# Transformer layer on one core: first layer norm in pairs and partly on VectorE, gate arithmetic on GpSimd, first weight codes loaded between two halves of the modulation, low weights awaited one product later

### What is the reference?

```python
mod = (silu(c) @ wmod).reshape(1, 6, 1, 512)
sa, ca, ga, sb, cb, gb = (mod[:, i] for i in range(6))
ga = (2 * (ga >= 0) - 1) * maximum(abs(ga), 0.25)      # gb in the same way
h = layernorm(x) * (1 + ca) + sa
q, k, v = (h @ ((codes - 8) * repeat(scales, 128)) for each of q, k, v)   # rotary positions on q and k
x = x + ga * (attention(q, k, v) @ dequantized(qw_o, scales_o))
h = layernorm(x) * (1 + cb) + sb
x = x + gb * (h @ W_base.T + b_base + top-2 mix of 8 LoRA experts of rank 16, times 2)
```

### What does the change do?

- First layer norm: variance and inverse deviation are computed for two tiles at a time on GpSimd. Tiles 0 to 3 are then applied by VectorE, as (x - mean) * inverse deviation in one operation, without a shift. Tiles 4 to 7 stay on ScalarE; their shift is computed on VectorE for two tiles at a time.
- The gates' sign and size, and the product of the gate with the output scales, move from VectorE (five operations) to GpSimd (six); VectorE's and ScalarE's first additions to the output wait for them.
- The loads of the first weights' codes and scales go between the second and the third piece of the modulation's first part.
- TensorE's first projections wait for the low part of the weights only ahead of the third product of a tile's first step; the first two need the high part alone.
- The scheduler's costs, arrival times and preferences have new values, so the order of tasks differs in the whole program.

```diff
-        work.add(*(("dve", 0.3) if n else ("pool", 0.45)), "variance", t, n, [("aggregate", t, n, 0)])
-        work.add("pool", 0.65, "deviation", t, n, [("variance", t, n, 0)])
-        work.add("act", 0.2, "shift", t, n, [("deviation", t, n, 0)])
-        work.add("act", 0.6, "normed", t, n, [("shift", t, n, 0)] + [("turn", 5, 5, 0)] * n)
+        if n:
+            work.add("dve", 0.3, "variance", t, n, [("aggregate", t, n, 0)])
+            work.add("pool", 0.65, "deviation", t, n, [("variance", t, n, 0)])
+            work.add("act", 0.33, "shift", t, n, [("deviation", t, n, 0)])
+            work.add("act", 0.72, "normed", t, n, [("shift", t, n, 0), ("turn", 5, 5, 0)])
+        elif i % 2:
+            work.add("pool", 0.28, "variance", t // 2, n, [("aggregate", t, n, 0)])
+            work.add("pool", 0.75, "deviation", t // 2, n, [("variance", t // 2, n, 0)])
+            if t >= ST // 2:
+                work.add("dve", 0.17, "shift", t // 2, n, [("deviation", t // 2, n, 0)])
+            for j in (t - 1, t):
+                if t < ST // 2:
+                    work.add("dve", 0.48, "normed", j, n, [("deviation", t // 2, n, 0)])
+                else:
+                    work.add("act", 0.75, "normed", j, n, [("shift", t // 2, n, 0)])
 
 
...
-X_ARRIVAL, MOD_ARRIVAL = (6.4, 7.9, 9.4, 10.9), 12.2
-CODES_ARRIVAL, ROPE_ARRIVAL, CONSTANTS = (17.2, 18.4, 22.2, 23.4, 24.6, 26.0), 21.0, 27.0
+X_ARRIVAL, MOD_ARRIVAL = (5.5, 6.9, 8.4, 9.9), (10.8, 12.1, 14.9, 16.2)
+CODES_ARRIVAL, ROPE_ARRIVAL, CONSTANTS = (14.0, 18.4, 22.2, 23.4, 24.6, 26.0), 21.0, 27.0
...
-    table.add("dve", 2.2, "gate_sign", 0, 0, [("columns", 2, KT - 1, 0)])
+    table.add("pool", 3.2, "gate_sign", 0, 0, [("columns", 2, KT - 1, 0)])
...
-NEAR, LATE, SETTLE = 0.45, 0.085, 26.4
-PREFERENCE, LEAD = 3.4, 31.9
...
+NEAR, LATE, SETTLE = 0.45, 0.085, 37.3
+PREFERENCE, LEAD = 5.7, 1
+FAVOUR = {"add": -8.2, "codes": 19.3, "codes_o": 17.8, "combine": 0.5, "ctx_low": 12.4, "first_part": 6.2, "high_o":
+          3.8, "low": 2.5, "low_o": 4.2, "out": 2.1, "output": -5.3, "project": -1.4, "rot_high": -6.9, "rot_low":
+          1.1, "rotate": -18, "scale_o": 1.4, "scores": -0.7, "turn": 1.6}
...
             for i in range(ST // 2):
                 x_pair(i)
             for c in range(KT):
+                if c == KT // 2:
+                    first_codes(0)
                 mod_piece(0, c)
-            first_codes(0)
             first_codes(1)
             sp.dma_start(cos_s[:, :], cos_t).then_inc(rope_loaded, 16)
...
-            def variance(t, n):
-
-                pool.wait_ge(ln_stats, ln(t, n))
-                pool.tensor_scalar(stats[:, t, 4:5], stats[:, t, 0:1], -1.0, 1.0, ALU.mult, ALU.mult).then_inc(ln_var, 1)
-                pool.tensor_scalar(stats[:, t, 2:3], stats[:, t, 1:2], EPS, 1.0, ALU.add, ALU.mult).then_inc(ln_var, 1)
+            def variance(i):
+
+                t = 2 * i
+                pool.wait_ge(ln_stats, ln(t + 1, 0))
+                pool.tensor_scalar(stats[:, pair(t), 2], stats[:, pair(t), 1], EPS, 1.0, ALU.add, ALU.mult).then_inc(ln_var, 1)
+                if t >= ST // 2:
+                    pool.tensor_scalar(stats[:, pair(t), 4], stats[:, pair(t), 0], -1.0, 1.0, ALU.mult, ALU.mult).then_inc(ln_var, 1)
 
             def deviation(t, n):
 
-                pool.wait_ge(ln_var, 2 * ln(t, n))
-                pool.tensor_tensor(stats[:, t, 3:4], stats[:, t, 2:3], small[:, 24:25], ALU.pow).then_inc(ln_rstd, 1)
+                if n:
+                    pool.wait_ge(ln_var, vars_of(POS[t], n))
+                    pool.tensor_tensor(stats[:, t, 3:4], stats[:, t, 2:3], small[:, 24:25], ALU.pow).then_inc(ln_rstd, 1)
+                else:
+                    pool.wait_ge(ln_var, vars_of(t, n))
+                    pool.tensor_tensor(stats[:, pair(2 * t), 3], stats[:, pair(2 * t), 2], small[:, 24:25].to_broadcast([P, 2]),
+                                       ALU.pow).then_inc(ln_rstd, 1)
+
+            def gate_sign():
+
+                gate_, sign, size = mod_col[:, 4:6, :].rearrange("p v c -> p (v c)"), small[:, 48:56], small[:, 56:64]
+                pool.wait_ge(mod_cols_done, columns_of(2, KT - 1))
+                pool.tensor_scalar(sign, gate_, 0.0, 2.0, ALU.is_ge, ALU.mult).then_inc(gate_chain, 1)
+                pool.wait_ge(gate_chain, 1)
+                pool.tensor_scalar(sign, sign, -1.0, 1.0, ALU.add, ALU.mult).then_inc(gate_chain, 1)
+                pool.wait_ge(gate_chain, 2)
+                pool.tensor_tensor(size, gate_, sign, ALU.mult).then_inc(gate_chain, 1)
+                pool.wait_ge(gate_chain, 3)
+                pool.tensor_scalar(size, size, 0.25, 1.0, ALU.max, ALU.mult).then_inc(gate_chain, 1)
+                pool.wait_ge(gate_chain, 4)
+                pool.tensor_tensor(gate_, size, sign, ALU.mult).then_inc(gate_chain, 1)
+                pool.wait_ge(gate_chain, 5)
+                pool.wait_ge(scale_o_loaded, 16)
+                pool.tensor_tensor(scale_o[:, :, :], scale_o[:, :, :],
+                                   mod_col[:, 4, :].unsqueeze(2).to_broadcast([P, KT, NKV * REP]), ALU.mult).then_inc(gate_chain, 1)
...
-            def shift(t, n):
-
-                act.wait_ge(ln_rstd, ln(t, n))
-                act.wait_ge(ln_var, 2 * ln(t, n))
+            def shift(t):
+
+                act.wait_ge(ln_rstd, deviations_of(POS[t], 1))
+                act.wait_ge(ln_var, vars_of(POS[t], 1))
                 act.activation(stats[:, t, 5:6], stats[:, t, 4:5], ACT.Copy, scale=stats[:, t, 3:4]).then_inc(ln_shift, 1)
 
             def normed(t, n):
 
-                act.wait_ge(ln_shift, ln(t, n))
+                act.wait_ge(ln_shift, shifts_of(place(t, n) if n else t // 2, n))
...
+            def shift(i):
+
+                t = 2 * i
+                dve.wait_ge(ln_rstd, deviations_of(i, 0))
+                dve.wait_ge(ln_var, vars_of(i, 0))
+                dve.tensor_tensor(stats[:, pair(t), 5], stats[:, pair(t), 4], stats[:, pair(t), 3], ALU.mult).then_inc(ln_shift, 1)
+
+            def normed(t):
+
+                dve.wait_ge(ln_rstd, deviations_of(t // 2, 0))
+                dve.tensor_scalar(x_in[:, t, :], x_in[:, t, :], stats[:, t, 0:1], stats[:, t, 3:4],
+                                  ALU.subtract, ALU.mult).then_inc(ln_normed_a, 1)
 
...
-            def gate_sign():
-
-                gate_, sign, size = mod_col[:, 4:6, :].rearrange("p v c -> p (v c)"), small[:, 48:56], small[:, 56:64]
-                dve.wait_ge(mod_cols_done, columns_of(2, KT - 1))
-                gate_link(dve.tensor_scalar(sign, gate_, 0.0, 2.0, ALU.is_ge, ALU.mult))
-                gate_link(dve.tensor_scalar(sign, sign, -1.0, None, ALU.add))
-                gate_link(dve.tensor_tensor(size, gate_, sign, ALU.mult))
-                gate_link(dve.scalar_tensor_tensor(gate_, size, 0.25, sign, ALU.max, ALU.mult))
-                dve.wait_ge(scale_o_loaded, 16)
-                gate_link(dve.tensor_tensor(scale_o[:, :, :], scale_o[:, :, :],
-                                            mod_col[:, 4, :].unsqueeze(2).to_broadcast([P, KT, NKV * REP]), ALU.mult))
 
...
-                pe.wait_ge(ln_normed, ln(t, 0))
+                pe.wait_ge(*((ln_normed_a, t + 1) if t < ST // 2 else (ln_normed, normed_by_act(t, 0))))
...
                 c, kt = u // KT, u % KT
                 if kt == 0:
                     free_bank(ring_place(0, "project", j, u))
-                    pe.wait_ge(*((w_first_lo_a, j + 1) if low_on_pool(j) else (w_first_lo_b, j - 1)))
+                    pe.wait_ge(w_first_hi, j + 1)
                 if j == 0:
                     pe.wait_ge((x_lo_done, h_lo_done)[c], kt + 1)
-                mm = product(project_at(0, j, KT * c), (w_hi[:, kt, j * HD:(j + 1) * HD], w_first_lo[kt // 2][:, kt % 2, j * HD:(j + 1) * HD]),
-                             (h_hi[:, kt, c * CH:(c + 1) * CH], h_lo[:, kt, c * CH:(c + 1) * CH]), kt == 0, kt == KT - 1)
+                dst, cols, tokens_ = project_at(0, j, KT * c), slice(j * HD, (j + 1) * HD), slice(c * CH, (c + 1) * CH)
+                pe.matmul(dst, w_hi[:, kt, cols], h_hi[:, kt, tokens_], start=kt == 0, stop=False)
+                pe.matmul(dst, w_hi[:, kt, cols], h_lo[:, kt, tokens_], start=False, stop=False)
+                if kt == 0:
+                    pe.wait_ge(*((w_first_lo_a, j + 1) if low_on_pool(j) else (w_first_lo_b, j - 1)))
+                mm = pe.matmul(dst, w_first_lo[kt // 2][:, kt % 2, cols], h_hi[:, kt, tokens_], start=False, stop=kt == KT - 1)
                 if kt == KT - 1:
                     mm.then_inc(slot_filled, 1)
 
```

More of the change, by code:

```diff
@@ L286, in program_tasks @@
     for c in range(KT):
-        table.add("dve", 1.9, "columns", 0, c, [("silu_copy", 0, 0, 0)], MOD_ARRIVAL + 1.3 * c)
+        table.add("dve", 1.6, "columns", 0, c, [("silu_copy", 0, 0, 0)], MOD_ARRIVAL[c])
         table.add("dve", 1.5, "columns", 2, c, [("silu_rows", 1, 0, 0), ("columns", 0, c, 0)], 28.0 + 1.3 * c)
@@ L294, in program_tasks @@
```

(59 more changed lines are left out.)

### What does the profiler show before the change?

How to read it: one execution, slowest core, us unless ns; L and a number is a source line. 1 busy time by engine, 2 the same in 40 slices (tenths; PEclk the granted TensorE clock), 3 DMA queues, 4 the chain that set the end, 5 groups by cost and what they waited for, 6 DMA issues and landing times.

```text
span 962.1 us, 17693 instructions
## 1 busy us (share of the span) xinstructions
PE 929.6 (97%) x5406; PEld 801.0 (83%) x5406; DVE 873.0 (91%) x2147; ACT 750.7 (78%) x1577; POOL 763.7 (79%) x745
## 2 busy tenths in 40 slices
PE   4988999999999999999999999999999999999998
PEld 3766888898888988898888988898888988997776
DVE  5997999999989999899989999999998999888874
ACT  6667898788977887788887897788878887788641
POOL 4877789767996889868996889878996799667830
PEclk9999999999999999999999999999999999999999
DMA  9331100101010010101010010101010002011002
GB/s 323 123 124 52 56 1 1 56 1 39 18 35 23 22 34 18 39 2 50 7 40 18 23 35 18 39 12 45 1 45 13 23 1 67 16 62 57 25 8 81
DMA packets 20879, 39.73 MB, mean 41 GB/s; under 512 B 3241, under 2 KB 6705, under 8 KB 20785
## 3 DMA queue, kind: packets, MB, share of 16 engines
q1 hardware_dynamic: 20784, 38.60, 12.5%
HBM read 36.50 MB, written 2.10 MB: 40 GB/s over the span
## 4 chain that ended last, share of the span: by engine, by line
PE 72%; POOL 11%; DVE 8%; issue 5%; ACT 3%; DMA 0%; POOLq 0%; SPq 0%; DVEq 0%; ACTq 0%
PE ring L1780 14%; PE bank L1816 10%; PE bank L1694 6%; PE bank L1696 6%; PE bank L1695 6%; PE ring L1800 5%; PE ring L1801 5%; PE ring L1802 5%; PE bank L1839 4%; PE bank L1840 4%; POOL acc L1063 3%; POOL prob L1070 3%; POOL w_hi L1042 1%; DVE proj_f L1479 1%; POOL proj_f L1029 1%
## 5 line engine op out<-in xcount | busy, mean ns | idle before, releaser
L1070 POOL TENSOR_SCALAR prob<-prob,inv_sum 128x1024 f32<-128x1024 f32 (+7 forms) x256 | 192.5, 760 | 98.0 <-DVE inv_sum L1504 95.8
L1251 ACT ACTIVATE prob<-prob,neg_max 128x1024 f32<-128x1024 f32 (+7 forms) x256 | 198.1, 778 | 60.3 <-DVE neg_max L1545 58.2
L1552 DVE TENSOR_TENSOR pt_lo<-bank,pt_hi 128x512 fp32r<-128x512 f32 x288 | 196.7, 683 | 19.2 <-ACT pt_hi L1123 18.5
L1123 ACT ACTIVATE pt_hi<-bank 128x512 fp32r<-128x512 f32 x288 | 171.7, 598 | 38.7 <-PE bank L1696 32.7
L1816 PE MATMUL bank<-ident,prob 128*128 128x128 f32 x1152 | 171.8, 273 | 3.0 <-DVE pt_lo L1552 2.4
L1816 PEld LDWEIGHTS bank<-ident,prob 128*128 128x128 f32 x1152 | 140.0, 140 | 31.7 <-DVE pt_lo L1552 5.6
L1780 PE MATMUL ring<-h_hi,w_hi 128*128 128x512 f32 x336 | 138.6, 412 | 2.6 <-POOL w_hi L1042 1.4
L1800 PE MATMUL ring<-k_hi,q_hi 128*128 128x512 f32 (+5 forms) x384 | 137.2, 357 | 4.0 <-DVE neg_max L1545 3.7
L1545 DVE CUSTOM_DVE_ANT_0 prob<-ring,mask 128x512 f32<-128x512 f32 (+5 forms) x256 | 135.2, 530 | 3.4 <-PE ring L1802 3.0
L1839 PE MATMUL bank<-ctx_hi,wo_codes 128*128 128x256 f32 x512 | 133.9, 288 | 3.5 <-ACT part_b L1285 3.0
L1780 PE MATMUL ring<-h_lo,w_hi 128*128 128x512 f32 x336 | 132.3, 394 | 0.0
(11 more groups left out here) (207 smaller groups left out, 2177.5 us busy)
## 6 DMA issues: line engine op xcount, KB each, us to landing
w_int<-in_qkv_w SPq DMA_DIRECT2D x28, 384.0 KB, 3.0
w_int<-in_o_w SPq DMA_DIRECT2D x32, 256.0 KB, 2.6
acc<-in_mod_t SPq DMA_DIRECT2D x12, 512.0 KB, 6.5
prob<-in_hid SPq DMA_DIRECT2D x4, 512.0 KB, 5.1
out_x<-acc SPq DMA_DIRECT2D x8, 256.0 KB, 2.0
prob<-in_first_s SPq DMA_DIRECT2D x5, 256.0 KB, 9.0
cos_s<-in_hid SPq DMA_DIRECT2D x4, 256.0 KB, 3.9
sin_s<-in_hid SPq DMA_DIRECT2D x4, 256.0 KB, 3.1
```

The lines of the kernel that those rows point to most:

```text
L1070: ins = pool.tensor_scalar(probs(t, g), probs(t, g), inv_sum[:, u:u + 1], 1.0, ALU.mult, ALU.mult)
L1123: act.activation(dst, src, ACT.Copy).then_inc(done, 1)
L1251: ins = act.activation(probs(t, h + i), probs(t, h + i), ACT.Exp, bias=neg_max[:, u:u + 1], scale=-1.0, accum_out=row_sum[:, u:u + 1])
L1552: dve.tensor_tensor(pt_lo[:, u, :], pt_ps[u][:, :], f32(pt_hi[:, u, :]), ALU.subtract).then_inc(pt_lo_done, 1)
```

### What were the times without the change?

| | |
|---|---|
| time, median of 3 | 964.18 us (963.58 to 965.98) |
| the profiled execution: its time, its span | 963.85 us, 962.1 us |
| TensorE (PE) busy | 929.6 us, 97% |
| VectorE (DVE) busy | 873.0 us, 91% |
| ScalarE (ACT) busy | 750.7 us, 78% |
| GpSimd (POOL) busy | 763.7 us, 79% |
| granted TensorE clock, mean of the span | 0.998 |

### Faster or slower?

New time over old: 1.0055, so slower.

The changed kernel takes 970.4 us (median of 6, 969.1 to 971.7) against 965.1 us for the kernel before on the same chip: ratio 1.0055, 95% interval 1.004 to 1.0069. It is slower by half a per cent where 958.5 us was forecast. The span of the profiled execution is 967.8 us, of which TensorE is busy 930.4 us, as long as before (929.6); VectorE 873.7, ScalarE 743.6, GpSimd 765.3 us; the mean granted clock is 0.991 (0.998 before).

The account below looks back on a forecast made before the run. The prediction took TensorE to bound the kernel, busy 929.6 of 962.1 us. From 964.2 us it took 2.2 us for start-up and 3.5 us for the gates, giving 958.5 us, range 955.3 to 962.3.

Parts of the forecast that it names:

- the term for the new order: From 80 to 920 us, where the scheduler's new values reorder the work: little expected, up to 2 us either way.
- The rival that the prediction named as the strongest: Over the eight groups: GpSimd's longer queue delays queries' low parts, new order costs TensorE some 5 us; 967 us; slower 0.08.
- The start-up step: Before the first projection: relieved ScalarE, earlier codes and a later wait for low weights win 2.2 us.
- The gate step: From 60 to 80 us: gates leave VectorE's queue, GpSimd gets them ahead of its rotary sums; wins 3.5 us.

### Why was the prediction wrong?

**The main cause.** The change came with new values for the scheduler, and these reorder the last attention group and the second layer so that TensorE stands still more often there. With only the last group's order put back to that of the kernel before, the changed kernel took 961.4 us instead of 970.4 and was faster than the kernel before (ratio 0.9948, 0.9932 to 0.9965). Those 9.0 us (10.3 by the two ratios) are more than the whole loss of 5.3 us.

**What failed: the term for the new order.** The prediction gave the reordering "up to 2 us either way", since TensorE idled only some 10 us in the 840 us from 80 to 920 us. That idle time bounds what a new order can win; it does not bound what one can lose. The gain was in fact larger than allowed: TensorE's idle time from 160 to 800 us fell from 5.1 to 1.0 us, and two kernels that differ only in the order of the middle took 965.8 and 961.4 us. The loss came in the last group, which the prediction did not look at: at the same amount of TensorE work, the changed kernel loses 21.1 us from 750 us of work to the last matmul, the kernel before 9.8 us. That a wait in the middle is filled with other groups' work, and that in the last group little is left to fill one, is a reading of the traces; no run shows it by itself. The rival that the prediction named as the strongest, about 5 us lost over the eight groups together, came to 967 us, the nearest of its numbers to the 970.4 measured, but by the wrong place: up to 750 us of work the groups together were faster, and TensorE's 2.8 us for GpSimd's low part of the queries stood there with the gates on either engine.

**One knot in the last group.** The timeline of the changed kernel shows it (start us, us, what, idle time before and what ended it):

```profile
893.04 1.28 POOL L1055 TENSOR_TENSOR proj_f<-proj_f 128x512 f32<-128x512 f32 x1
...
895.40 0.38 SPq L972 DMA_DIRECT2D prob<-in_spread_t  x1
...
898.07 1.26 POOL L1049 TENSOR_TENSOR prob<-prob,proj_f 128x512 f32<-128x512 f32 x1 [3.75 <-DMA prob<-in_spread_t]
...
899.29 1.26 POOL L1061 TENSOR_TENSOR prob<-prob,proj_f 128x512 f32<-128x512 f32 x1
900.51 1.80 POOL L1074 TENSOR_TENSOR q_lo<-proj_f,w_hi 128x768 fp32r<-128x768 f32 x1
900.58 0.63 ACT L1181 ACTIVATE k_hi<-prob 128x512 fp32r<-128x512 f32 x1 [3.63 <-POOL prob L1061]
901.12 0.58 ACT L1181 ACTIVATE ctx_hi<-bank 128x512 fp32r<-128x512 f32 x1
...
902.46 0.47 PE L1756 MATMUL ring<-w_hi,h_hi 128*128 128x512 f32 x1 [4.10 <-POOL q_lo L1074]
```

GpSimd is free at 894.3 us, but next in its list are the gates on the bias and on the LoRA weights (L1049, L1061), whose data a transfer issued up to 895.4 us brings only at 898.1. Behind them stands the low part of the second layer's last weights (q_lo), whose input ScalarE had ready at 896.4 us. TensorE waits 4.1 us for it, and its granted clock is at half for 3.4 us from 903.3 us on, just after that stop. In the kernel before, GpSimd made that low part first:

```profile
899.93 1.85 POOL L1018 TENSOR_TENSOR q_lo<-proj_f,w_hi 128x768 fp32r<-128x768 f32 x1
902.77 1.28 POOL L993 TENSOR_TENSOR prob<-prob,proj_f 128x512 f32<-128x512 f32 x1 [1.00 <-DMA prob<-in_spread_t]
```

The wait for the transfer then held nobody up. ScalarE's list has the same fault: the high part of the LoRA weights (k_hi), which hangs on that transfer, stands ahead of the context of tile 4 (ctx_hi). Moving only GpSimd's task changed nothing (972.1 us), because ScalarE's queue then held back the turned sums, 3.5 us at 907 us. Moving both gave 966.9 us, 3.5 us less.

The other 5.5 us of the last group's 9.0 were not taken apart by runs; the traces show where they lie, and the cause stays open there. Beyond the knot, which is 3.6 us, the changed kernel loses two more sums against the kernel before. With both moves TensorE still loses 10.1 us between 828 and 864 us of work (the kernel before 6.0), in gaps of at most 1.4 us from start to start. And the last 4 us of work take 7.5 us, where the kernel before needs 4.1: ahead of the last expert products, at 957.8 us, TensorE waits for VectorE's low part of the LoRA rows, and then the clock is at half.

```profile
PE bank L1770 <- DVE q_lo L1743: 1.9, 1, 1.9
```

(These sums are larger than 5.5 us because the run with the whole old order loses about 2 us at the splice of its two orders.)

**The start-up step failed twice.** It expected 2.2 us from relieving ScalarE, from the earlier codes and from the later wait for the low weights. ScalarE was relieved (busy 5.1 instead of 8.6 us from 10 to 20 us) and TensorE's last transpose ahead of the first projection started at 20.02 instead of 21.30 us, yet that projection began at 24.81 instead of 25.12 us and at 20 us of TensorE work the changed kernel was 1.5 us behind. In place of the low part of the first weights their high part had become the wait, which the sum did not have. VectorE's new order put the second half of the first weights' scaling behind work on the tokens; it ran at 22.60 us instead of 19.31, although VectorE had been idle for 1.95 us up to 21.27. The kernel before, and the changed kernel:

```profile
19.31 0.42 DVE L1398 SCALAR_TENSOR_TENSOR prob<-w_f,prob 128x256 f32<-128x256 int32 x1
```

```profile
22.60 1.49 DVE L1469 SCALAR_TENSOR_TENSOR prob<-w_f,prob 128x256 f32<-128x256 int32 x1
```

TensorE then stood for 4.5 us, and its granted clock was at half for 10.2 us, 22.7 to 32.9 us, in which 512-column matmuls start every 0.43 us instead of 0.23. In the kernel before they also start every 0.43 us at first, but only from 25.12 to 27.8 us (the clock of 1.00 that the profile prints for 10 to 30 us does not show it, since the records of the clock begin at 28.0 us there). The first codes landed at 13.9 and 14.8 us instead of 16.1 and 16.6, which was of no use to a list that asks for the second of them later. And even a good start was not passed on: with the three tasks on the first weights moved ahead, the projection began at 23.21 us and the kernel was 3.4 us ahead at 10 us of work, but it took 970.1 us, no less than the changed kernel within the noise (ratios 1.0035, 1.0019 to 1.005, and 1.0055). In its trace 2.0 us of the lead are gone by 28 us of work, where VectorE is busy 20.0 of 20 us (40 to 60 us) and TensorE waits for it; the kernel before has VectorE busy 19.7 us in the same window. The other 1.4 us, and 1.1 us more, go between 44 and 48 us of work, where the clock is at half for 6.8 us in this trace and not in the changed kernel's; by 60 us of work the two stand at the same time. So a full VectorE explains part of why the earlier start was not passed on, and the clock the rest in this execution; no run parts the two. The prediction priced only TensorE's waits in front of the first projection and neither of these.

**The gate step held in direction and about in size, but not for its reason.** It gave 3.5 us for taking the gates from VectorE; with the gates alone put back there the kernel took 973.9 us instead of 970.4 (by the ratios 3.9 us more), though up to 3 us of difference between single executions falls into the same stretch. On GpSimd the six operations take 1.9 us in all. The reason given was that GpSimd gets them ahead of its rotary sums. It ran them from 77.36 us, 10.9 us after the last of these sums of the first group, and no wait of TensorE names them. Nor did TensorE's idle time shrink as the step had it: from 60 to 80 us it is 4.1 us against 4.5, since a wait of 2.8 us for GpSimd's low part of the queries stands where 3.3 us for row maxima stood. The clock, whole there instead of at half for 3.4 us, makes up more of the gain.

**The sum.** The changed kernel up to 80 us with the old order behind it takes 965.8 us, ratio 0.9998 (0.9987 to 1.001), so the gates' gain and the failed start cancel within about 1 us. The traces agree: against the kernel before, the changed kernel is 1.5 us behind at 20 us of work and 0.8 us ahead at 60. Behind it come 4.4 us won in the middle (965.8 to 961.4, both of one session) and 9.0 us lost in the last group (961.4 to 970.4).

**The clock.** TensorE's granted clock is at one of two levels, 2.4 GHz or 1.2 GHz. In the changed kernel it fell during the idle 4.5 us before the first projection, just after the stop at 898 us and in the last drain: 17.1 us at half are recorded from 19.3 to 965 us. The kernel before has 3.4 us (at 69 us) in records that begin at 28.0 us; ahead of them it ran at half as well, as its matmuls' steps show: 128-column ones start every 0.21 us up to 21.3 us, against 0.11 us at the full clock, and those of 512 columns every 0.43 us up to 27.8 us. The changed kernel had that rate up to 19.3 us. The Trainium skill (TensorE: Matmul & The Clock Gate, Part 1) says that the clock is gated down when the array has been idle and comes back with activity; the trace agrees in each of the three places. It does not fall at every stop, though: after the changed kernel's idle 2.8 us at 69 to 72 us it stayed whole, and with the first weights early it was at half for 6.8 us from 71.1 us, after a stop for the same 2.8 us.

### What carries over to other kernels?

Idle time of the bounding engine in a stretch is an upper bound for what a new order wins there, and says nothing of what it may lose; when a change touches the scheduler's values, the last stage needs its own look: here it gave back 11.3 us where the middle won 5.0. Where an engine goes through a fixed list, a task that waits for a transfer should stand behind all that is ready without it, and it has to be cleared on every engine of the chain, as one swap alone won nothing here. Before pricing an earlier start, look for the first stretch where some engine is busy throughout: here 2.0 of 3.4 us were gone behind it.

### What did the runs show of the hardware?

VectorE's gate operations on 8 elements per partition took 1.2 us each while GpSimd was working on whole tiles, but for the first of them (0.40 us, at 62.37 us). The timeline of the kernel before:

```profile
61.45 2.56 POOL L978 TENSOR_TENSOR acc<-acc,prob 128x512 f32<-128x512 f32 x2
...
62.81 1.22 DVE L1460 TENSOR_SCALAR small<-small 128x8 f32<-128x8 f32 x1
```

The operation that starts at 62.81 ends at 64.03 us, with GpSimd's second tile (64.01). On GpSimd the same arithmetic took 0.20 to 0.26 us an operation. The scaling of the first weights took 0.42 us alone at 19.31 us before, and 1.49 us in the changed kernel, at 22.60 us, while GpSimd made a low part from 22.16 to 23.80 us:

```profile
22.16 1.64 POOL L1074 TENSOR_TENSOR h_lo<-prob,h_hi 128x512 fp32r<-128x512 f32 x1 [7.96 <-DVE prob L1519]
```

From these times the price of the gates on VectorE looks to be mostly time behind GpSimd. The Trainium skill (SBUF — State Buffer, "SBUF: two separate sides") says that GpSimd shares a pair of ports with those VectorE operations that run in a two-port mode or have two inputs in SBUF, and that one instruction holds it to its end while the other waits; the ends that coincide above agree with that, though no run here took the contention away by itself.
